# Typed linear layers of a graph kernel: node rows sorted by type and one product per tile, in place of sixteen masked products per tile

## The diff under test

The transposing and masking phases of the four typed layers go. One new phase, `phase_type_slots`, runs once: from the 16 counts of types it gives every node a slot in an order by type, in which each type begins at a new tile (40 tiles in place of 25), gives each tile its type, and writes zeros over the sorted array in DRAM. `phase_by_type` then, in each typed layer, scatters the 25 tiles of rows into the sorted array in DRAM (25 indirect transfers of GpSimd), waits for all of them, reads the 40 sorted tiles back, turns each on TensorE, multiplies it by the matrix of its type, which TensorE picks by a register loaded from `type_of`, copies the product out on ScalarE, writes it to DRAM, waits for all writes, and gathers the rows back in node order (25 indirect transfers). For kqv the gathered key and value rows are turned on TensorE once more.

```diff
-def phase_typed(nc, S, name, source_t, weights, node_type, outs):
...
+TT = -(-(N_PAD + R16 * (P - 1) + 1) // P) - 1
+QUAD = 4
...
+def phase_type_slots(nc, S, sorted_rows):
+    F = NT * R16
+    with Phase(nc, "types") as ph:
+        blank = ph.sb("blank", [P, TT, D])
+        kind, hot = ph.sb("kind", [P, NT]), ph.sb("hot", [P, NT, R16])
+        cum, ahead = ph.sb("cum", [P, NT + 1, R16]), ph.sb("ahead", [P, NT, R16])
+        tiles_i, tiles = ph.sb("tiles_i", [P, R16], I32), ph.sb("tiles", [P, R16])
+        begin, place = ph.sb("begin", [P, R16]), ph.sb("place", [P, NT])
+        reach, kind_of = ph.sb("reach", [1, TT, R16]), ph.sb("kind_of", [1, TT])
+        ps_before, ps_total = ph.ps("before", [P, 512]), ph.ps("total", [P, 512])
+        s_blank, s_clear, s_dve, s_count = (ph.sem(n) for n in ("blank", "clear", "dve", "count"))
         with nc.Block() as block:
             @block.sync
             def _(sp):
                 sp.wait_ge(s_blank, 1)
+                sp.dma_start(sorted_rows.rearrange("(t p) d -> p t d", p=P), blank[:]).then_inc(s_clear, 16)
+                sp.wait_ge(s_clear, 16)
+            @block.tensor
+            def _(pe):
+                pe.wait_ge(s_dve, 2)
+                columns = hot[:].rearrange("p a y -> p (a y)")
+                nc.tensor.matmul(ps_before[:, 0:F], S.before[:], columns, start=True, stop=True)
+                nc.tensor.matmul(ps_total[:, 0:F], S.ones[:], columns, start=True, stop=True).then_inc(s_count, 1)
             @block.vector
             def _(dve):
+                ch = Chain(dve, s_dve)
+                ch.link(nc.vector.tensor_copy(kind[:], S.type_col[:]))
+                ch.link(nc.vector.tensor_tensor(hot[:], over(S.iota_row[:, 0:R16], NT), wide(kind[:], R16), ALU.is_equal))
+                nc.vector.memset(blank[:], 0.0).then_inc(s_blank, 1)
+                nc.vector.memset(begin[:, 0:1], 0.0)
+                ch.link(nc.vector.memset(cum[:, 0, :], 0.0))
+                dve.wait_ge(s_count, 1)
+                for a in range(NT):
+                    ch.link(nc.vector.tensor_tensor(cum[:, a + 1, :], cum[:, a, :], ps_total[:, a * R16:(a + 1) * R16], ALU.add))
+                ch.link(nc.vector.tensor_scalar(tiles_i[:], cum[:, NT, :], float(P - 1), None, ALU.add))
+                ch.link(nc.vector.tensor_scalar(tiles_i[:], tiles_i[:], 7, None, ALU.logical_shift_right))
+                ch.link(nc.vector.tensor_copy(tiles[:], tiles_i[:]))
+                for y in range(R16 - 1):
+                    ch.link(nc.vector.tensor_tensor(begin[:, y + 1:y + 2], begin[:, y:y + 1], tiles[:, y:y + 1], ALU.add))
+                ch.link(nc.vector.tensor_tensor(reach[:], wide(S.iota_row[0:1, 0:TT], R16), over(begin[0:1, :], TT), ALU.is_ge))
+                ch.link(nc.vector.tensor_reduce(kind_of[:], reach[:], AX_X, ALU.add))
+                ch.link(nc.vector.tensor_scalar(S.type_of[:], kind_of[:], -1.0, None, ALU.add))
+                ch.link(nc.vector.tensor_tensor(ahead[:], ps_before[:, 0:F].rearrange("p (a y) -> p a y", y=R16), cum[:, 0:NT, :], ALU.add))
+                ch.link(nc.vector.tensor_scalar(begin[:], begin[:], float(P), None, ALU.mult))
+                ch.link(nc.vector.tensor_tensor(ahead[:], ahead[:], over(begin[:], NT), ALU.add))
+                ch.link(nc.vector.tensor_tensor(ahead[:], ahead[:], hot[:], ALU.mult))
+                ch.link(nc.vector.tensor_reduce(place[:], ahead[:], AX_X, ALU.add))
+                ch.link(nc.vector.tensor_copy(S.type_slot[:], place[:]))
+def phase_by_type(nc, S, name, source, weights, function, sorted_rows, typed_rows, target, turned=(), stage=()):
+    n_out, QUADS, HALF = len(weights), TT // QUAD, TT // QUAD // 2
+    W, RING, BANKS = n_out * D, 3, 4
+    GROUPS = [range(a, min(a + QUAD, NT)) for a in range(0, NT, QUAD)]
+    def got_by(r, groups):
+        return sum(len(GROUPS[g]) for g in range(r, groups, RING)) * 16
+    with Phase(nc, name) as ph:
+        w = ph.sb("w", [P, n_out, R16, D])
+        halves = stage or [ph.sb(f"x_in{z}", [P, HALF * QUAD * D])[:] for z in range(2)]
+        x_in = [h[:, 0:HALF * QUAD * D].rearrange("p (q c d) -> p q c d", c=QUAD, d=D) for h in halves]
+        xt = ph.sb("xt", [P, 2, QUAD * P])
+        rows = ph.sb("rows", [P, RING, QUAD, W])
+        ps_t = ph.ps("turned", [P, 2, 512])
+        ps_o = ph.ps("product", [P, BANKS, 512])
+        s_scat, s_w, s_tr, s_cp, s_mm, s_ev, s_back, s_kept, s_moved_k, s_moved_v = (
+            ph.sem(n) for n in ("scat", "w", "tr", "cp", "mm", "ev", "back", "kept", "moved_k", "moved_v"))
+        s_x = [ph.sem(f"x{q}") for q in range(QUADS)]
+        s_got = [ph.sem(f"got{r}") for r in range(RING)]
+        s_wr = [ph.sem(f"wr{r}") for r in range(RING)]
+        with nc.Block() as block:
+            @block.gpsimd
+            def _(pool):
+                for a in range(NT):
+                    pool.indirect_dma_start(sorted_rows, bass.IndirectOffsetOnAxis(ap=S.type_slot[:, a:a + 1].bitcast(U32), axis=0),
+                                            source[:, a, :], None).then_inc(s_scat, 16)
+                for r in range(RING):
+                    pool.wait_ge(s_wr[r], len(range(r, QUADS, RING)) * 16)
+                for g, tiles in enumerate(GROUPS):
+                    if turned and g >= RING:
+                        pool.wait_ge(s_back, g - RING + 1)
+                        pool.wait_ge(s_kept, g - RING + 1)
+                    for c, a in enumerate(tiles):
+                        pool.indirect_dma_start(rows[:, g % RING, c, :] if turned else target[:, a, :], None, typed_rows,
+                                                bass.IndirectOffsetOnAxis(ap=S.type_slot[:, a:a + 1].bitcast(U32), axis=0)).then_inc(s_got[g % RING], 16)
+                if not turned:
+                    for r in range(RING):
+                        pool.wait_ge(s_got[r], got_by(r, len(GROUPS)))
+            @block.sync
+            def _(sp):
+                for o, weight in enumerate(weights):
+                    sp.dma_start(w[:, o], weight.rearrange("t d o -> d t o")).then_inc(s_w, 16)
+                sp.wait_ge(s_scat, NT * 16)
+                piece = sorted_rows.rearrange("(t p) d -> p t d", p=P)
+                for q in range(QUADS):
+                    at = slice(q * QUAD, (q + 1) * QUAD)
+                    sp.dma_start(x_in[q // HALF][:, q % HALF], piece[:, at, :]).then_inc(s_x[q], 16)
+                piece = typed_rows.rearrange("(t p) d -> p t d", p=P)
+                for q in range(QUADS):
+                    sp.wait_ge(s_ev, (q + 1) * QUAD)
+                    sp.dma_start(piece[:, q * QUAD:(q + 1) * QUAD, :], rows[:, q % RING]).then_inc(s_wr[q % RING], 16)
             @block.tensor
             def _(pe):
+                def turn(q):
+                    pe.wait_ge(s_x[q], 16)
+                    if q >= 2:
+                        pe.wait_ge(s_cp, q - 1)
+                    for c in range(QUAD):
+                        mm = nc.tensor.transpose(ps_t[:, q % 2, c * P:(c + 1) * P], x_in[q // HALF][:, q % HALF, c, :], S.ident[:])
+                    mm.then_inc(s_tr, 1)
+                turn(0)
+                pe.wait_ge(s_w, 16 * n_out)
+                for q in range(QUADS):
+                    if q + 1 < QUADS:
+                        turn(q + 1)
+                    _, kinds = nc.values_load_multi_w_load_instructions(
+                        S.type_of[0:1, q * QUAD:(q + 1) * QUAD], engines=[mybir.EngineType.PE], min_val=0, max_val=R16 - 1,
+                        skip_runtime_bounds_check_because="a count of the types that begin at the tile or before, less one")
+                    pe.wait_ge(s_cp, q + 1)
+                    for c in range(QUAD):
+                        t = q * QUAD + c
+                        if t >= BANKS:
+                            pe.wait_ge(s_ev, t - BANKS + 1)
+                        for o in range(n_out):
+                            mm = nc.tensor.matmul(ps_o[:, t % BANKS, o * D:(o + 1) * D], xt[:, q % 2, c * P:(c + 1) * P],
+                                                  w[:, o, bass.ds(kinds[c], 1), :].rearrange("p t d -> p (t d)"), start=True, stop=True)
+                        mm.then_inc(s_mm, 1)
+                if turned:
+                    for g, tiles in enumerate(GROUPS):
+                        pe.wait_ge(s_got[g % RING], got_by(g % RING, g + 1))
+                        if g == 0:
+                            pe.wait_ge(s_cp, QUADS)
+                            pe.wait_ge(s_ev, TT)
+                        if g >= 2:
+                            pe.wait_ge(s_moved_k, g - 1)
+                            pe.wait_ge(s_moved_v, g - 1)
+                        for bank, o in ((ps_t, turned[0][1]), (ps_o, turned[1][1])):
+                            for c in range(len(tiles)):
+                                mm = nc.tensor.transpose(bank[:, g % 2, c * P:(c + 1) * P], rows[:, g % RING, c, o * D:(o + 1) * D], S.ident[:])
```

(47 more changed lines are left out.)

## The program it belongs to

```python
def typed_linear(x, t, W):                       # x (3125, 128), t in 0..15, W (16, 128, 128)
    y_all = jnp.einsum('nd,tdo->nto', x, W)
    return jnp.take_along_axis(y_all, t[:, None, None], axis=1)[:, 0]

def gt_layer(x, ntype, ...):
    k = typed_linear(x, ntype, Wk).reshape(n, H, HS)
    q = typed_linear(x, ntype, Wq).reshape(n, H, HS)
    v = typed_linear(x, ntype, Wv).reshape(n, H, HS)
    ...                                          # attention over 103125 edges, summed to hag
    h = jax.nn.silu(typed_linear(hag, ntype, Wa))
    ...                                          # mixed with x by a gate of the type, then normalized
```

## Where the time went without the edit

| what | value |
|---|---|
| median of three runs | 9964.13 us (9955.42 to 9973.85) |
| the profiled execution's own time | 9972.31 us |
| its span in the trace | 9970.4 us |
| busy: TensorE products / VectorE / GpSimd / ScalarE | 56% / 60% / 52% / 21% |
| mean granted TensorE clock over the span | 0.625 of full speed |
| chain that ended last | under 1% on any line (the last normalization) |

### One profiled run, no edit

How to read it: one execution, slowest core, us unless ns; L and a number is a source line. 1 busy time by engine, 2 the same in 40 slices (tenths; PEclk the granted TensorE clock), 3 DMA queues, 4 the chain that set the end, 5 groups by cost and what they waited for, 6 DMA issues and landing times. The chain is left out here.

```text
span 9970.4 us, 154434 instructions
## 1 busy us (share of the span) xinstructions
PE 5593.8 (56%) x40227; PEld 4708.8 (47%) x40228; DVE 5997.3 (60%) x16389; ACT 2112.3 (21%) x4125; POOL 5197.2 (52%) x5010
## 2 busy tenths in 40 slices
PE   2664882444444444566333358667774686677754
PEld 1443772222234444565333347355663684466644
DVE  6669995888864544202444432577775525777756
ACT  0120003666630000000000000433332004333320
POOL 0688776777527777000777720077774000677750
PEclk6555555555555556788656579666666896566667
DMA  4001441333312223344211121944443109444430
GB/s 147 21 23 44 142 141 47 85 86 85 93 55 76 76 76 72 112 116 143 64 51 51 52 37 36 395 120 124 123 123 71 24 1 393 140 123 124 123 82 19
DMA packets 775788, 976.42 MB, mean 98 GB/s; under 512 B 230819, under 2 KB 589788, under 8 KB 749508
## 3 DMA queue, kind: packets, MB, share of 16 engines
q0 software_dynamic: 186880, 336.04, 13.5%
q1 hardware_dynamic: 290422, 415.17, 12.3%
q10 hardware_dynamic: 298318, 223.32, 7.7%
HBM read 639.97 MB, written 329.94 MB: 97 GB/s over the span
## 5 line engine op out<-in xcount | busy, mean ns | idle before, releaser
L1376 POOL DMA_INDIRECT att_ring<-kv_rows,rec_d x1664 | 1718.1, 1033 | 1968.4 <-issue 1153.3
L1822 PE MATMUL sum_o<-sum_ring,sum_hot 128*128 128x129 f32 (+1 forms) x3328 | 777.2, 427 | 1260.1 <-DVE sum_ring L1765 695.5
L1822 PEld LDWEIGHTS sum_o<-sum_ring,sum_hot 128*128 128x128 f32 x3328 | 723.3, 330 | 1294.5 <-issue 1294.4
L824 POOL DMA_INDIRECT rec_s_dram<-scat_s_stage,scat_s_slots x806 | 1032.2, 1281 | 550.7 <-DMA scat_s_slots<-slot_s 309.3
L1696 POOL DMA_INDIRECT sum_ring<-rows,rec_d x832 | 798.8, 960 | 991.0 <-ACTq L1684 724.7
L1696 POOL DMA_INDIRECT sum_ring<-in_x,rec_s x832 | 810.2, 974 | 506.8 <-issue 264.6
L1518 PE MATMUL att_o<-att_ring,att_hot 128*128 128x144 f32 x3328 | 811.5, 432 | 373.1 <-DVE acc L1419 373.1
L1518 PEld LDWEIGHTS att_o<-att_ring,att_hot 128*128 128x128 f32 x3328 | 753.7, 315 | 408.5 <-issue 227.4
L824 POOL DMA_INDIRECT rec_d_dram<-scat_d_stage,scat_d_slots x806 | 774.6, 961 | 260.4 <-issue 235.7
L1506 PE MATMUL att_q<-att_q_parts,att_hot_t 128*128 x4992 | 672.0, 263 | 231.5 <-issue 156.7
L1419 DVE TENSOR_TENSOR acc<-acc,att_o 128x144 f32 x1664 | 505.4, 304 | 342.3 <-issue 114.3
(11 more groups left out here) (499 smaller groups left out, 11891.8 us busy)
## 6 DMA issues: line engine op xcount, KB each, us to landing
kv_rows<-expkv_out SPq DMA_DIRECT2D x200, 1024.0 KB, 11.2
blocks<-acc ACTq DMA_DIRECT2D x135, 512.0 KB, 3.2
att_row<-row_d SPq DMA_DIRECT2D x208, 256.0 KB
acc<-dst_key ACTq DMA_DIRECT2D x62, 832.0 KB, 6.3
sum_block<-blocks SPq DMA_DIRECT2D x650, 64.0 KB
sum_block<-blocks ACTq DMA_DIRECT2D x600, 64.0 KB
sum_row<-row_s SPq DMA_DIRECT2D x104, 256.0 KB
att_ring<-kv_rows,rec_d POOLq DMA_INDIRECT x1664
```

Source lines behind the costliest of these rows:

```text
L824: pool.indirect_dma_start(records, bass.IndirectOffsetOnAxis(ap=slots[:, k, c:c + 1].bitcast(U32), axis=0), stage[:, k, c, :], None).then_ ...
L1376: pool.indirect_dma_start(ring[:, g % U, c, 0:2 * D], None, table, bass.IndirectOffsetOnAxis(ap=records[:, at, field:field + 1].bitcast(U3 ...
L1822: mm = nc.tensor.matmul(sums(k, c), hot[:, k, c, :], ring[:, k, c, :], start=True, stop=True)
```

## On the chip

Run time went down by 4.9%.

The changed kernel takes 9471.65 us (four runs, 9470.47 to 9473.24) against 9964.02 us before (four runs as well): a ratio of 0.9506, 95% interval 0.9489 to 0.9522, which is 492 us less.

The account below looks back on a forecast made before the run. The typed layers, alone between barriers, were taken as on the path, paced by TensorE in kqv and VectorE in wa. 930 - 2 x (150 + 118) - 28 = 366 us saved; predicted 9605 us, range 9550 to 9690.

Parts of the forecast that it names:

- The main cause: In the typed layers: their length is on the path, 930 us in two rounds, all goes; products fall from 1200 to 120.
- the sorted order is paid for in indirect transfers: In each new typed layer: 25 scatters and 25 gathers in series, scattering 32 us, gathering 32 to 45 us.
- The forecast's price of a scatter: GpSimd's indirect transfer into the sorted array: about 1.25 us each with issue, 32 us for 25, hiding the load of weights.
- the sum of the new stretches: New typed layers: 2 x (150 + 118) us for kqv and wa, plus 28 us for slots, taken from 930 us.
- 15 us of register loads in each layer: TensorE in the new typed layers: an estimated 15 us more for loading registers, on top of kqv's 37 us.
- the price of a gather: GpSimd's gathers back to node order: 1.73 us each for wide rows, so 32 to 45 us for 25.
- the phase of slots: New phase run once: a chain of some 55 small VectorE operations, costing some 28 us.
- The products: TensorE in kqv: 120 products in place of 1200, plus 40 transposes, at 0.23 us each, 37 us.
- Barrier, landings and tail: In each new typed layer: some 20 us together, beside transfers, products and register loads.
- the forecast's 135 us for the old stretch: Old wa layer, 7709.6 to about 7844: VectorE's sixteen masked copies of 3.37 us and a 1.00 us wait set it.
- That wa gains little: The wa layers: nearly all the saving is in kqv, since wa's two indirect passes cost half of what they replace.
- The way to a slower kernel: Scattered and gathered rows several times slower, 6 us for each of 200 transfers: about 10500 us; slower had chance 0.03.

## Review

### Why the prediction had the direction right and the size wrong

The forecast was 9605 us, 359 us less, with a range of 9550 to 9690 us; the kernel became 492 us faster, at 9471.65 us, below the whole range. The runs told here stood beside runs of the kernel before that took 9975.67 us; the changed kernel's ratio of 0.9506 is 9482.9 us there.

**The main cause was named rightly.** Before, each tile met all sixteen matrices, 48 products in kqv, and for each row fifteen of the sixteen products with a matrix were products with zeros. When the kernel before kept everything but made only two of the sixteen masked copies and products, it took 9366.8 us (one run), 609 us less; a tile of kqv went from 11.86 us to 3.81 and 2.48 us. The phases that the change drops (transposes, a wait of 20.5 us for weights) were still in that run. So the gain is the work on the wrong types, which a sorted order does without.

**That the sorted order is paid for in indirect transfers was named rightly, too.** GpSimd issues a scatter every 1.26 us and a gather every 1.25 us, 200 of them in the four layers, 251 us of the 443.5 us that the new stretches last. They stand in series with the rest: with each tile scattered twice the kernel took 9615.49 us, 133 us more, against 126 us worked out from 100 further transfers of 1.26 us. The forecast's price of a scatter, 1.25 us, was right.

**The failed step was the sum of the new stretches, above all two of its terms: 15 us of register loads in each layer, and the price of a gather.** The forecast had 150 us for kqv, 118 for wa and 28 for the phase of slots; the trace has 112, 100 and 20.6. Term by term, in kqv:

- The products were put at 37 us and the register loads on TensorE at 15 us more. The stage took 34.6 us together. With the matrices taken from fixed places and no register loaded, the kernel took 9486.56 us, a ratio of 0.9513 (0.9497 to 0.9528) beside 0.9506 with them, where 60 us less would have given 0.9446: they cost nothing that shows, and the 15 us, for which no row stood, were 60 us of error over the four layers.
- The gathers were put at 32 to 45 us, and a sum of 150 needs the upper end. That price, 1.73 us each for wide rows, came from adding to the busy time of the attention's 1664 gathers the 1153 us of idle ahead of them that were marked as issue. Of these, 652.1 us are one wait ahead of the first gather, until the phases before were done; what is left is 0.30 us each. In the new phases a gather came every 1.25 us, or 31 us a layer, for wide rows as for narrow ones: up to 14 us of error in each kqv.
- Barrier, landings and tail were put at 20 us; they are 15 us (2.0 at the start, 4.0 behind the scatters, 3.8 behind the writes, 5.3 at the end).

The errors all lie on one side: 38 us in each kqv, 7 us in the phase of slots, and 22 us in each wa. For wa, the forecast's 135 us for the old stretch leave out the 3.8 us in which the next phase waits for its own loads; without them the new stretch is 96 us and not 118, 22 us less, of which the register loads are 15 and the smaller waits, 15 us in place of 20, most of the rest. Together that is 2 x 38 + 7 + 2 x 22 = 127 us, and 366 + 127 = 493 us, close to the 492 measured. The forecast of 9605 us was 7 us above what its own sum gives, 9964 - 366 = 9598 us.

**That wa gains little was wrong.** It was put at 17 us a round, because the two indirect passes cost half of what they replace. With kqv changed and wa as before, the kernel took 9564.8 us, 82 us above the changed kernel: wa is worth some 40 us a round. Its two indirect passes do cost 62 us, but the 40 tiles of transposes and products and the landing of the writes between them take only 21.3 us (7543.89 to 7565.19). The forecast also took VectorE's masked copies for the pace of the old wa layer. The rows show VectorE waiting 1.00 us in each tile for TensorE, which was busy for 3.83 of the 4.37 us of a tile and waited 0.54 us for ScalarE's copy; the sum does not hang on this.

**The way to a slower kernel did not come about.** It needed 6 us for each indirect transfer; no median of them is over 0.96 us of work, with 0.30 us of idle.

### What to carry to other kernels

A masked loop over all types pays for every type, although each row needs one; in this kernel, sorting rows by type in memory, with each type begun at a new tile, replaced it by one product per tile and matrix, at the price of 40 tiles in place of 25 and of one scatter and one gather of every tile, at the pace of the engine that issues them. Take that pace from the start times of neighbouring instructions, not from a group's idle time, which can hold a wait for earlier phases whatever it is marked as: the longest single wait of the group, here 652.1 us, shows it. Put no price on something, here the register loads on TensorE, for which no row stands: give it as a range that begins at nothing.

### What the runs showed of the hardware

The work of an indirect transfer on GpSimd did not follow its bytes. The view of a tile's instructions in the changed kernel has the gathers of 1536-byte rows (kqv) and of 512-byte rows (wa) side by side, with duration min/median/max and first and last start:

```profile
L2094 POOL DMA_INDIRECT kqv_rows<-typed_rows,type_slot x50: 942/946/974, 5950.2 to 7751.4; - x50
L2094 POOL DMA_INDIRECT hag<-typed_rows,type_slot x50: 940/944/972, 7565.2 to 9365.7; - x50
```

The end of such an instruction is not the landing of its data: the last gather of a group of four ended at 5979.93, and VectorE's copy that waited for the group began at 5982.20, 2.3 us later. The Trainium skill states on its page "Perfetto Trace Analysis", in "DMA Instruction — SWDGE (GPSIMD)": the profiler's end is when the last descriptor has been generated, not when the data has moved. The trace agrees in that VectorE was released only 2.3 us after the end.

TensorE's granted clock was not the same in all stretches. In the kernel before the granted clock was 0.99 over the products of kqv (5887 to 6187) and 0.98 over those of wa, near the level of 2.4 GHz. The changed kernel, after 53 us in which TensorE waited for rows, shows this (columns as above):

```profile
5911.00:5918.00 7.00, 6.09 (x32) 5.60 (x32) 1.38 (x2) 1.34 (x3) 0.00 (x0) 0.57 1.08 289
5918.00:5945.00 27.00, 27.00 (x245) 27.00 (x244) 5.53 (x8) 17.24 (x36) 0.00 (x0) 1.00 0.73 255
```

It began near the level of 1.2 GHz and reached the upper one early in the stage; the first four tiles' products, in which the clock rose, took 4.37 us and the next 2.84. In the run of the kernel before with only two of the sixteen types, kqv began at 0.50 and went on at 1.00, while wa stayed at 0.50 to its end, with TensorE busy 30.4 us of 46. So that run, part of which went at the lower level, does not show all that the left-out products were worth at the full clock.
